# The two products that turn a carried row into columns, moved between the sums of two tiles

**Trace summary.** The page is one execution under the profiler, slowest core; times in us unless marked ns, Lnnn a source line. Parts: engine busy times, 40 slices in busy tenths (PEclk is TensorE's granted clock), DMA queues, the critical chain, the costliest instruction groups (busy, mean ns, idle before and its releaser), DMA issues. The chain is left out here.

```text
span 2167.6 us, 37345 instructions
## 1 busy us (share of the span) xinstructions
PE 1761.7 (81%) x8563; PEld 1311.8 (61%) x8563; DVE 1460.9 (67%) x7827; ACT 836.5 (39%) x2861; POOL 1505.4 (69%) x1582
## 2 busy tenths in 40 slices
PE   1588889878987898789847777898789778978997
PEld 1355657756765576567735545676567556755675
DVE  7777567666775677567536666777677757766774
ACT  0233335244433443344323333443354335433543
POOL 7467777676767576767547777777777577767772
PEclk9888889997998799889968888899899889988998
DMA  8655545454444445445454445445455444544451
GB/s 201 121 119 123 113 119 122 107 123 122 108 116 110 115 108 118 108 103 116 100 134 125 113 120 120 129 114 126 114 144 128 101 122 121 129 101 108 119 125 26
DMA packets 352099, 254.30 MB, mean 117 GB/s; under 512 B 51839, under 2 KB 325753, under 8 KB 351865
## 3 DMA queue, kind: packets, MB, share of 16 engines
q1 hardware_dynamic: 301945, 148.64, 26.3%
q0 software_dynamic: 49920, 103.11, 22.0%
HBM read 239.81 MB, written 11.80 MB: 116 GB/s over the span
## 5 line engine op out<-in xcount | busy, mean ns | idle before, releaser
L608 POOL DMA_INDIRECT planes<-hidden,src_idx x780 | 751.0, 963 | 310.7 <-issue 238.5
L1651 PE MATMUL ps_sum<-planes 128*128 128x260 f32 x3120 | 939.9, 446 | 14.8 <-ACT planes L1970 8.6
L608 POOL DMA_INDIRECT planes<-features,src_idx x728 | 697.8, 959 | 295.1 <-issue 238.5
L1651 PEld LDWEIGHTS ps_sum<-planes 128*128 128x128 f32 x3120 | 639.8, 220 | 182.4 <-ACT planes L1970 49.8
L1095 DVE CUSTOM_DVE_ANT_0 product<-planes,ps_vec 128x256 f32<-128x256 f32 x1560 | 550.5, 416 | 52.3 <-PE ps_vec L1600 46.6
L1970 ACT ACTIVATE planes<-planes,alpha 128x128 f32<-128x128 f32 x1560 | 492.6, 392 | 3.9
L1059 DVE TENSOR_SCALAR planes<-column,rel 128x128 f32<-128x128 f32 x1560 | 321.1, 295 | 1.2
L1139 DVE SCALAR_TENSOR_TENSOR peak_b<-head_pen,ps_chain,peak_a 128x13 f32<-128x13 bf16 (+1 forms) x120 | 28.8, 240 | 388.7 <-PE ps_chain L1634 388.7
L1934 ACT ACTIVATE window_t<-ps_turns 128x128 f32<-128x128 f32 x120 | 32.8, 273 | 607.0 <-PE ps_turns L1592 599.4
L1627 PE MATMUL ps_chain<-shift_down,run_fwd 128*1 128x128 f32 x240 | 52.3, 304 | 193.5 <-DVE run_bwd L1120 193.1
L2012 ACT ACTIVATE cells<-spare 128x300 f32<-128x300 f32 x104 | 43.8, 421 | 274.4 <-PE spare L1721 274.0
(11 more groups left out here) (307 smaller groups left out, 2241.3 us busy)
## 6 DMA issues: line engine op xcount, KB each, us to landing
planes<-edge_attr SPq DMA_DIRECT2D x120, 832.0 KB
planes<-hidden,src_idx POOLq DMA_INDIRECT x780
planes<-features,src_idx POOLq DMA_INDIRECT x728
src_row<-row_table SPq DMA_DIRECT2D x8, 832.0 KB
hot_edges<-edge_attr SPq DMA_DIRECT2D x8, 832.0 KB, 8.0
hidden<-result SPq DMA_DIRECT2D x60, 64.5 KB
window<-x SPq DMA_DIRECT2D x60, 64.0 KB
window<-hidden SPq DMA_DIRECT2D x60, 64.0 KB
```

The costliest lines, as they stand in the source:

```text
L608: nc.gpsimd.indirect_dma_start(planes[:, X_OF[slot], t, 0:width], None, what[0:N, :], bass.IndirectOffsetOnAxis(ap=src_idx[:, slot, t:t + ...
L1651: ins = T.matmul(ps_sum[b][:, 0:S_COLS], planes[:, HOT_OF[slot], t, 0:D], added_of(slot, t), start=t == 0, stop=alone and t == K - 1)
```

**Old kernel.**

| | before |
|---|---|
| time, median of 3 (us) | 2162.71 |
| profiled execution: time / span (us) | 2169.39 / 2167.6 |
| TensorE matmul busy | 1761.7 us, 81% |
| VectorE busy | 1460.9 us, 67% |
| ScalarE busy | 836.5 us, 39% |
| GpSimd busy | 1505.4 us, 70% |
| mean granted TensorE clock | 0.892 |
| edge sums on TensorE (L1651), 1560 tiles, two passes each | 939.9 us |
| carried sums (L1660), 118 groups | 73.9 us |
| the two products in question (L1634), 120 groups | 73.5 us |

**Task.**

```python
h = x
for l in range(2):
    hh = h @ W[l]
    rh = r_h @ Wr[l]
    hs = hh[src]
    a = Att[l]
    e = hs @ a[:d] + (hh @ a[d:2 * d])[dst] + rh @ a[2 * d:]
    e = jnp.where(e > 0, e, NEG_SLOPE * e)
    alpha = _segment_softmax(e, dst, n)      # softmax over the edges of one dst
    msg = alpha[:, None] * (hs + rh)
    agg = jax.ops.segment_sum(msg, dst, num_segments=n)
    h = jax.nn.relu(agg + hh @ Loop[l])
out = _layernorm(x + h, axis=-1)
```

**Modification.** In every step that has a group after it, and in which the rows are laid out before tile 10 (all but the last two steps of the last turn of a layer), the two products stand behind the sum of tile 9; the sums of tiles 10 to 12 and the carried sums follow them. Nothing else is changed: the products wait for `carried_made` as before, and `summed_up` is released by the carried sums as before.

```diff
-        TURN_AT, FEATURES_AT, ROWS_AT, TURNED_AT = 3, 6, 8, 5
+        TURN_AT, FEATURES_AT, ROWS_AT, COLUMNS_AT, TURNED_AT = 3, 6, 8, 10, 5
...
-                            ins = add_edges(slot, n, range(rows_at, K), not has_before)
+                            columns_early = has_after and rows_at < COLUMNS_AT
+                            if columns_early:
+                                add_edges(slot, n, range(rows_at, COLUMNS_AT))
+                                back_to_columns(after, n + 1)
+                            ins = add_edges(slot, n, range(COLUMNS_AT if columns_early else rows_at, K), not has_before)
                             if has_before:
                                 ins = add_carried(slot, n)
                             ins.then_inc(summed_up, 1)
-                            if has_after:
+                            if has_after and not columns_early:
                                 back_to_columns(after, n + 1)
```

**After the run.** Faster: a run takes 1.1% less time than it did.

| | before | after |
|---|---|---|
| time, median (us) | 2165.74 (4 runs) | 2141.19 (4 runs, 2128.43 to 2170.33) |
| ratio, 95% interval | | 0.9893 (0.9852 to 0.9933) |
| profiled execution: span (us) | 2167.6 | 2137.9 |
| TensorE matmul busy | 1761.7 us, 81% | 1772.8 us, 83% |
| VectorE busy | 1460.9 us, 67% | 1467.5 us, 69% |

The changed kernel is faster by about 1%. The ratio goes by fast runs alone and leaves out the one of 2170.33 us, a slow run with a granted clock of 0.863 where the other three had 0.883 to 0.888. The two intervals do not overlap, so the size of the gain is known only to lie somewhere from 0.05% to 1.5%; what sets the two measurements apart was not found. The sign is the same in both.

A forecast was written before the change was run, and what follows sets the result against it. TensorE and VectorE were taken to hold each other up, with GpSimd's gathers limiting the gain. The sum was 2162.7 - 54 - 10 + 24 = 2123 us, 8 times in 10 between 2080 and 2165.

The forecast's parts named there:

- faster by over 1%: Whole kernel: the forecast outcome of a time more than 1% below the kernel before, given chance 0.62.
- The gain: VectorE's next step: total starts 0.9 us earlier in some 60 of 80 steps where TensorE waits, 54 us less.
- The cap by the sums: VectorE's total needs the carried sums, so only 0.9 us of the columns' about 2 us can be used.
- The small gain in the other steps: TensorE, remaining steps: perhaps 0.2 us less waiting for the peak and the output buffer, 10 us in all.
- The stall of TensorE ahead of the products: TensorE waits for late row scans, three tiles left: some tenths usually, 1.5 us in 16 steps, about 24 us back.
- GpSimd as the limit: Gathers take 990 of 1018 us in layer 2: not much over 30 us savable there, somewhat more in layer 1.
- Slower, the other way out: Late row scans stall TensorE before tiles 10 to 12, 0.3 us a step: 2195 us; slower by over 1%, chance 0.12.

**Why the prediction was right in sum, and where a step failed.**

The prediction was 2123 us, in a range of 2080 to 2165; the measured 2141.19 us lies in it, as does a repeat with 2149.77. The range is wide: the kernel before, at 2165.74 us, lies just outside it. Of the 40 us forecast the first measurement found 24.6 us (1.1%), the second 8.6 us (0.3%), so "faster by over 1%" held in the first and not in the second.

**What made the time.** A turn has twelve steps, 0 to 11, one gathered group each. The early columns gain in five of them (0, 7, 9, 10, 11) and lose in the other seven. With the columns early in these five alone the kernel took 2116.55 us against 2158.34, 41.8 us less; with them early in the other seven alone, 2182.63 us, 24.3 us more. The net of both, 17.5 us, lies between the two measured gains of the full change.

**The gain, right in kind.** The prediction said that VectorE, freed of its wait for the two columns, would begin its next step 0.9 us sooner in 60 steps, 54 us in all. In the five steps VectorE's next total came 0.89 us sooner on the mean (6.12 us behind the row scan before, 5.23 after), its next fused products 0.87 us sooner, and the whole gain was 41.8 us in 46 steps (five in each of ten turns, without the last two steps of each layer). The count of 60 was too large, because it went by the steps in which TensorE waits for the backward scan. TensorE waits so in step 1 too, in all ten turns, 18.8 us in the kernel before, and those steps together came out 2.4 us shorter at tile 10. That the mean of a step hits 0.9 is in part luck: step 7 won 1.3 us each time by the profile, for the reason below, and the other four less.

**The cap by the sums, right.** The prediction said that only 0.9 us of the 2 us can be used, as VectorE's next step begins with the total, which needs the sums. In step 9 of the second turn of layer 2 the total came 0.79 us sooner and then waited 0.82 us for the sums, while the columns' own wait fell by 1.75 us (2.81 to 1.06). With the columns two tiles later, behind tile 11, the total stood at the same 3.71 us behind the row scan. Step 7 is outside this cap, because VectorE has the dense group's one-hot tiles to make between the peak and the total: it won 13.0 us in the profile, and 6.1 with the columns behind tile 11.

**The small gain in the other steps, wrong.** The prediction gave them 10 us, and early columns there made the kernel slower by 24.3 us (2182.63 against 2158.34). It left out a second cap. In steps 1 to 4 VectorE's fused products need the destination scores, which TensorE makes behind the carried sums and the dense group's cells. The total came 0.58 us sooner there, the products 0.16 us later; their wait for these scores grew from 40.8 to 70.1 us.

**The stall of TensorE ahead of the products, wrong in place and cause.** The prediction took back 24 us because TensorE would stall by 1.5 us for VectorE's late row scan in steps 6 and 8. The gap on TensorE ahead of the two products, added up over all turns, was under 0.3 us in step 6 and none in step 8: in step 8 TensorE first lays out the dense group's rows, and the row scan is long done. That the other seven steps cost 24.3 us, so near to 24, is luck. What step 8 costs is TensorE's clock, which the prediction put at nothing. In step 8 TensorE waits over 4 us for the backward scan and the granted clock falls to 0.50. With the two 128x1 products in the middle of the tile sums it stayed there for 17.1 to 20.5 us in six turns of eight (five in a repeat); with the columns late in that step alone, for 10.2 us in each of the eight, and the kernel was 14 us faster (2135.64 against 2149.77).

The stall exists in steps 1, 4 and 5 of layer 2, where the residual's sum and two pieces of the dense group stand ahead of the row scan. In the timeline of the changed kernel, step 1 of the second turn of layer 2 (start, us, instruction, idle before and its releaser):

```profile
1343.29 0.38 PE L1629 MATMUL ps_chain<-shift_up,run_bwd 128*1 128x128 f32 x2
...
1344.47 0.52 DVE L1291 TENSOR_SCALAR keyed<-iota,key_c 128x588 f32<-128x588 f32 x1
1344.91 0.40 DVE L1125 TENSOR_TENSOR_SCAN carried<-mask_row,ps_chain 1x128 f32<-1x128 bf16 x1
1345.24 0.38 DVE L1127 TENSOR_TENSOR_SCAN carried<-mask_row,ps_chain 1x128 f32<-1x128 bf16 x1
...
1345.68 0.60 PE L1634 MATMUL ps_chain<-ones,carried 1*128 1x1 f32 x4 [0.94 <-DVE carried L1127]
1346.21 1.58 PE L1651 MATMUL ps_sum<-planes 128*128 128x260 f32 x6
```

The row is ready for VectorE at 1343.67, the scan starts at 1344.91, and TensorE idles 0.94 us with three tiles at hand. In all its matmuls waited 8.7 us this way; 1.6 us of that stand at the starts of the two layers and were there before, so the change added 7.1 us, under a third of what was charged for it. With the columns behind tile 11 the 8.7 us fell to 2.5.

**GpSimd as the limit, not reached by the change and not refuted.** The prediction kept its 2123 us because not much over 30 us could be saved in layer 2 and somewhat more in layer 1. The changed kernel's layer 2 saved nothing, and VectorE waited for gathers 22.7 us in all, as before (22.1). The kernel with the columns behind tile 11 took 2112.55 us and saved 25.3 us from scan to scan in layer 2 and 33.0 in layer 1. Its gathers of layer 2 ran from 1076.1 to 2071.6, 995.5 us, close to the 990 us that the prediction had worked out as their least.

**Slower, the other way out, did not come.** It needed a stall of 0.3 us in every step, which over the 116 steps that the edit reaches makes 2197 us (the prediction had 2195); the 7.1 us that were added are 0.06 us a step.

What stays open: why step 6 of layer 2 takes about 1 us more per turn with early columns at either tile, and how the loss in steps 1 to 6 splits between the stall and the clock. Against the kernel with early columns in the five gaining steps alone (2116.55 us), the one that has them early everywhere but in step 8 (2135.64 us) is still 19 us slower. TensorE's low-clock time differs by 26 us between the two (467 and 441), and half of it would be 13 us. The Trainium skill, "TensorE: Matmul & The Clock Gate", section "Terms", puts the penalty at the low-clock time times (1 - K/N), where K/N is the granted share of the clock; at 0.50 that is half. No run here shows it by itself, as none changed the clock alone: between the columns behind tile 9 and behind tile 11 it gives an estimate of 22.5 us where the spans differ by 28.7, and between the full change and the five gaining steps alone one of 27.5 us where they differ by 18.0.

**What to carry to other kernels.**

Move a hand-over forward only until the next thing its consumer waits for is the later one: behind tile 11 the columns did as much as behind tile 9 except in step 7, and the kernel was 2% faster than before instead of 0.3 to 1%. Everything that jumps a queue pushes back what it jumps, so look on each kind of step for who waits for whom; the same edit gained 41.8 us in five steps of twelve and cost 24.3 us in the other seven. And be wary of putting tiny products into a run of large ones just after TensorE has stood idle: look at the granted clock behind it.

**What was not expected of the hardware.**

- With the same work, where two 128x1 products stood changed how long TensorE kept the lower clock after an idle stretch. With them between the tile sums it was 17.1 us or more in 16 turns of 32 (four executions); with the ten tile passes in one piece never over 13.7 us in 24 (three executions). Over the kernel the low-clock time ranged from 441 to 514 us among six orders of the same instructions.
- At the lower level the four passes of the two products took 1.01 us, against 0.60 at full clock, and ten tile passes with nothing between 4.70 us against 2.46.
- Of TensorE's two rows in the waits, the one of the weight loads overstates what TensorE lost: for the carried row it shows 36.6 us, the one of the matmuls 8.7 us. For most of the loads' wait, matmuls ahead of them were still running.
